# A state-space layer with a feed-forward layer: the scans of a block in two pairs

**Profile.** How to read it: one execution, slowest core, us unless ns; L and a number is a source line. 1 busy time by engine, 2 the same in 40 slices (tenths; PEclk the granted TensorE clock), 3 DMA queues, 4 the chain that set the end, 5 groups by cost and what they waited for, 6 DMA issues and landing times.

```text
span 1780.8 us, 33313 instructions
## 1 busy us (share of the span) xinstructions
PE 1730.7 (97%) x8672; PEld 1308.7 (73%) x8672; DVE 1313.5 (74%) x2040; ACT 992.6 (56%) x1985; POOL 540.7 (30%) x460
## 2 busy tenths in 40 slices
PE   7899999999999999999999999999999999999998
PEld 6677777777777777777777777777777777688876
DVE  6887888688868886888688868886888688872235
ACT  5455765476547654765467546754676467532221
POOL 2554343134313431343134313430443134210000
PEclk9899999999999999999999999999999999899999
DMA  4125543054305440544044404440444054202100
GB/s 154 59 89 163 129 126 101 19 129 125 101 18 130 124 102 17 130 123 103 15 130 122 107 15 129 122 107 15 123 114 123 14 129 113 75 26 70 46 24 35
DMA packets 175610, 160.06 MB, mean 90 GB/s; under 512 B 68896, under 2 KB 151072, under 8 KB 175392
## 3 DMA queue, kind: packets, MB, share of 16 engines
q1 hardware_dynamic: 175520, 159.22, 33.5%
HBM read 150.23 MB, written 8.91 MB: 89 GB/s over the span
## 4 chain that ended last, share of the span: by engine, by line
PE 81%; issue 5%; DVE 2%; ACT 1%; POOL 1%; DVEq 0%; ACTq 0%; POOLq 0%
PE ip L997 45%; PE ip L1144 19%; PE yp L1094 10%; PE ip L1201 3%; PE tr L1072 3%; DVE red L837 1%; POOL work L377 1%; PE yp L1137 1%; ACT df L510 0%; ACT df L508 0%; DVE work L746 0%; ACT work L483 0%; ACT yt_hi L518 0%; DVE m_sb L784 0%; ACT wo_hi L532 0%
## 5 line engine op out<-in xcount | busy, mean ns | idle before, releaser
L997 PE MATMUL ip<-x_hi,w_hi 128*128 128x512 f32 x1264 | 528.0, 418 | 1.8 <-DVE xc L687 1.7
L997 PE MATMUL ip<-x_hi,w_lo 128*128 128x512 f32 x1264 | 502.9, 398 | 0.0
L997 PE MATMUL ip<-x_lo,w_hi 128*128 128x512 f32 x1264 | 500.5, 396 | 0.0
L687 DVE SCALAR_TENSOR_TENSOR xc<-ip,prm,xc 128x510 f32<-128x510 f32 (+2 forms) x432 | 320.2, 741 | 165.5 <-ACT xc L437 164.4
L997 PEld LDWEIGHTS ip<-x_hi,w_hi 128*128 128x128 f32 x1264 | 238.0, 188 | 90.1 <-issue 42.2
L784 DVE SCALAR_TENSOR_TENSOR m_sb<-df,g_sb 128x384 f32<-128x384 f32 x512 | 277.0, 551 | 19.1 <-issue 16.2
L997 PEld LDWEIGHTS ip<-x_hi,w_lo 128*128 128x128 f32 x1264 | 238.8, 189 | 57.0
L997 PEld LDWEIGHTS ip<-x_lo,w_hi 128*128 128x128 f32 x1264 | 239.8, 190 | 47.4
L508 ACT ACTIVATE df<-cum_i,neg_cum_j 128x256 f32<-128x256 f32 x512 | 239.3, 467 | 22.3 <-issue 17.4
L437 ACT ACTIVATE xc<-ip,prm 128x512 f32<-128x512 f32 x144 | 112.0, 777 | 231.6 <-PE ip L997 218.8
L1094 PE MATMUL yp<-m_sb,xs 128*64 128x256 f32 (+1 forms) x2048 | 225.0, 341 | 14.6 <-DVE m_sb L784 14.6
(11 more groups left out here) (113 smaller groups left out, 2085.9 us busy)
## 6 DMA issues: line engine op xcount, KB each, us to landing
w_raw<-in_pack SPq DMA_DIRECT2D x64, 514.5 KB, 3.6
wo_raw<-out_pack SPq DMA_DIRECT2D x64, 257.0 KB, 3.5
cum_i<-cum_scratch SPq DMA_DIRECT2D x128, 128.0 KB, 2.3
cum_i<-cum_scratch SPq DMA_DIRECT2D x128, 112.0 KB, 2.3
cum_i<-cum_scratch SPq DMA_DIRECT2D x128, 96.0 KB, 2.2
cum_i<-cum_scratch SPq DMA_DIRECT2D x128, 80.0 KB, 2.2
cum_i<-cum_scratch SPq DMA_DIRECT2D x128, 64.0 KB, 2.3
g_scratch<-work SPq DMA_DIRECT2D x8, 768.0 KB, 3.6
```

The lines of the kernel that those rows point to most:

```text
L687: dve.scalar_tensor_tensor(o[:, :, s:], i[:, :, :L - s], prm[:, par, col + 3 - s:col + 4 - s], o[:, :, s:], ALU.mult, ALU.add).then_inc(co ...
L997: last = pe.matmul(bank, r(w[:, par, at:at + P]), r(x[:, c, q * HALF:(q + 1) * HALF]), start=(n == 0), stop=(n == 3 * KC - 1))
```

**Starting point.**

| | before |
|---|---|
| time, median of 3 runs | 1785.26 us |
| the profiled execution's own time | 1782.65 us |
| its span | 1780.8 us |
| PE busy | 1730.7 us (97%) |
| DVE busy | 1313.5 us (74%) |
| ACT busy | 992.6 us (56%) |
| POOL busy | 540.7 us (30%) |
| granted TensorE clock, mean | 0.992 |
| projections, L997, on the chain that ended last | 45% of the span |
| output projection, L1144, on that chain | 19% |
| scans, L1094, on that chain | 10% |
| transpositions, L1072, on that chain | 3% |
| "issue" on that chain | 5% |

**Reference program.**

```python
zxbcdt = hidden_states @ in_proj_w.T                 # gate 8192, x 8192, B and C 8*128 each, dt 128
xBC = silu(causal_conv4(xBC) + conv_b)
dt = softplus(dt + dt_bias); xs = x * dt[..., None]
# per head (128 heads of 64, 8 groups), chunked in the reference, same as over the whole sequence:
#   y[i] = sum_{j<=i} (C_i . B_j) * exp(cum_i - cum_j) * xs[j]  + D * x[i]
y = y * silu(gate)
y = group_rms_norm(y) * norm_w                       # 8 groups of 1024
return y @ out_proj_w.T
```

**Patch.**

`m_sb` gets eight slots, one for each of the block's eight masked matrices, instead of four used in turn. TensorE's order within a block becomes unit 0, unit 1, scan 0, scan 1, unit 2, turn 0, unit 3, turn 1, scan 2, scan 3. ScalarE and VectorE get an order to go with it. In the burst the sum-of-squares matmul moves from the start of an odd chunk to its last quarter, and the first `square` moves into the group's last block.

```diff
-        m_sb = sb("m_sb", [P, 4, SC])
+        m_sb = sb("m_sb", [P, 8, SC])
 # ScalarE, one block
                 decay(k, 0)
+                decay(k, 1)
                 act.wait_ge(wo_in[par], (k - par) * 8 + 16)
...
                     x_tap0(k + 1, 0, nxt)
-                decay(k, 1)
...
                 if ahead == 2:
                     split_hi(k + 11, nxt)
                 if ahead:
+                    x_tanh(k + 1, 1, nxt)
+                decay(k, 3)
+                if ahead:
                     gate_tanh(k + 1, 0, nxt)
-                decay(k, 3, heads=(0,))
-                if ahead:
-                    x_tanh(k + 1, 1, nxt)
-                decay(k, 3, heads=(1,))
                 if last:
                     y_hi(g, 0)
+                    y_hi(g, 1)
+                    square(g, 0)
                 if ahead:
                     gate_tanh(k + 1, 1, nxt)
-                if last:
-                    y_hi(g, 1)
 # VectorE, one block
-                for b in (1, 2):
-                    if ahead:
-                        x_tap(k + 1, b - 1, 1, nxt)
-                        if b == 2:
-                            x_silu(k + 1, 0, nxt)
-                    score(k, b, 0)
-                    if ahead:
-                        x_tap(k + 1, b - 1, 2, nxt)
-                    score(k, b, 1)
-                    if ahead:
-                        x_tap(k + 1, b - 1, 3, nxt)
+                score(k, 1, 0)
+                if ahead:
+                    x_tap(k + 1, 0, 1, nxt)
+                score(k, 1, 1)
+                if ahead:
+                    x_tap(k + 1, 0, 2, nxt)
+                    x_tap(k + 1, 0, 3, nxt)
+                    x_tap(k + 1, 1, 1, nxt)
+                    x_silu(k + 1, 0, nxt)
+                    x_tap(k + 1, 1, 2, nxt)
+                score(k, 2, 0)
+                if ahead:
+                    x_tap(k + 1, 1, 3, nxt)
+                score(k, 2, 1)
+                dve.wait_ge(wo_in[par], (k - par) * 8 + 16)
+                y_skip(k, 0, par)
+                if ahead:
+                    x_silu(k + 1, 1, nxt)
+                score(k, 3, 0)
                 if ahead:
                     x_times_dt(k + 1, 0, nxt)
-                score(k, 3, 0)
-                dve.wait_ge(wo_in[par], (k - par) * 8 + 16)
-                if last:
-                    y_skip(k, 0, par)
-                if ahead:
-                    x_silu(k + 1, 1, nxt)
                 score(k, 3, 1)
                 if ahead:
                     gate(k + 1, 0, nxt)
                 if not last:
-                    y_skip(k, 0, par)
                     gate(k + 1, 1, nxt)
 # VectorE, burst
+                sum_squares(0)
                 if not final:
                     gate(g * GB + GB, 1, 0)
-                sum_squares(0)
 # TensorE, one block
             def one(k, par, g, ahead=True):
+                for j in range(2):
+                    pe.wait_ge(out_free, g * TT + (j + 1))
+                    if ahead:
+                        unit(k + 10, par, j)
                 pe.wait_ge(ms_done, g * TT + 1)
-                for b in range(BATCH):
-                    if b < 2:
-                        pe.wait_ge(out_free, g * TT + (b + 1))
-                    if b > 0:
-                        scan(k, b - 1, par)
-                    if ahead:
-                        unit(k + 10, par, b)
-                        if b >= 2:
-                            turn(k + 1, b - 2, 1 - par)
-                scan(k, BATCH - 1, par)
+                scan(k, 0, par)
+                scan(k, 1, par)
+                if ahead:
+                    for q in range(2):
+                        unit(k + 10, par, 2 + q)
+                        turn(k + 1, q, 1 - par)
+                scan(k, 2, par)
+                scan(k, 3, par)
 # TensorE, burst
-                    if c % 2 == 1:
-                        pe.wait_ge(red_done, g * TT + (t + 2))
-                        pe.wait_ge(ms_done, g * TT + (t + 1))
-                        pe.matmul(yp[:, 0, SS + t:SS + t + 1], red[:, :], ones[:, 0:1], start=True,
-                                  stop=True).then_inc(ss_done, 1)
...
+                        if c % 2 == 1 and (i, n) == (3, 0):
+                            pe.wait_ge(red_done, g * TT + (t + 2))
+                            pe.wait_ge(ms_done, g * TT + (t + 1))
+                            pe.matmul(yp[:, 0, SS + t:SS + t + 1], red[:, :], ones[:, 0:1], start=True,
+                                      stop=True).then_inc(ss_done, 1)
```

More of the change, by code:

```diff
@@ L540, in one, with square @@
                 if ahead:
+                    x_tanh(k + 1, 1, nxt)
+                decay(k, 3)
+                if ahead:
                     gate_tanh(k + 1, 0, nxt)
-                decay(k, 3, heads=(0,))
-                if ahead:
-                    x_tanh(k + 1, 1, nxt)
-                decay(k, 3, heads=(1,))
                 if last:
                     y_hi(g, 0)
+                    y_hi(g, 1)
+                    square(g, 0)
                 if ahead:
                     gate_tanh(k + 1, 1, nxt)
-                if last:
-                    y_hi(g, 1)
+            def square(g, t):
+                act.wait_ge(red_done, g * TT + (t + 1))
+                act.activation(sq[:, :, :], y_sb[:, :, t * P:(t + 1) * P], ACT.Square).then_inc(sq_done, 1)
             def burst(g, final=False):
[L554 to L558, removed]
                 if final:
@@ L564, in burst @@
                         y_hi(g, 2 * t + 2)
-                        square(t + 1)
+                        square(g, t + 1)
                         y_hi(g, 2 * t + 3)
@@ L783, in score @@
                 dve.wait_ge(exp_done, k * 8 + (u + 1))
-                dve.scalar_tensor_tensor(m_sb[:, u % 4, :], df[:, u % 2, 0:SC], 1.0, g_sb[:, b, :],
+                dve.scalar_tensor_tensor(m_sb[:, u, :], df[:, u % 2, 0:SC], 1.0, g_sb[:, b, :],
                                          ALU.min, ALU.mult).then_inc(m_done, 1)
@@ L789, in y_skip @@
                 x = x_act[:, par, q * HALF:(q + 1) * HALF]
-                dve.wait_ge(diag_done, k * 4 + (2 * q + 4))
+                dve.wait_ge(diag_done, k * 4 + (2 * q + 6))
                 dve.scalar_tensor_tensor(x, x, wo_raw[:, par, HID + 1:HID + 2], yp[:, q, :],
@@ L984, in _ @@
         def _(pe):
-            pe.sem_inc(diag_done, 2)
+            pe.sem_inc(diag_done, 4)
             pe.sem_inc(out_done, FIRST)
@@ L1095, in scan @@
                                          xs[:, par, 2 * b + j, h * HD:(h + 1) * HD],
-                                         m_sb[:, (2 * b + h) % 4, cols], start=(j == 0), stop=(j == 1),
+                                         m_sb[:, 2 * b + h, cols], start=(j == 0), stop=(j == 1),
                                          skip_group_check=True)
```

**Predicted.** The prediction took TensorE's own length, with its idle time around the scans, to bound the time. From 1785 it took 29 (blocks), 10 (group starts) and 4 (sum-of-squares wait), added 6 of new waiting: 1748 us, range 1732 to 1770.

**Effect.** The edit cost 1.0% of the run time.

The kernel after takes 1803.53 us (median of 4 runs, 1803.18 to 1804.09) against 1785.35 us for the kernel before (median of 4 runs): ratio 1.0105, 95% interval 1.009 to 1.012. It is slower by 18 us.

What follows compares the result with a forecast made beforehand.

Steps and rivals of the forecast that it cites:

- the sum-of-squares matmul sits three quarters into its chunk, which should hide about 4 of its 5.6 us of waiting: In the burst: the later sum-of-squares matmul was to hide about 4 of its 5.6 us of waiting, taking 4 us off.
- TensorE sets the pace where the change acts: In a block of 16.08 us TensorE is busy for 16.08, VectorE 13.34, ScalarE 11.46, so TensorE's own length sets the time.
- a merged scan saves 0.35 us, the transposition gives back 0.25, net 0.45 a block: In the blocks: two merged scans save 0.70 us, the first transposition gives back about 0.25; over 64 blocks 29 us saved.
- 0.1 us of new waiting a block: In the blocks: adjacent projection units and the third unit's wait for first-half taps add about 0.1 us each, 6 us.
- ten us go at the group starts: At new groups: the first scan comes one unit (2.8 us) later, removing about 10 of 14.6 us waiting for masked matrices.
- The rival: In the blocks: VectorE's and ScalarE's new order puts scores or taps on the path, 0.7 us a block, 1795 us; slower 0.04.

**Why the prediction was wrong.**

**The main cause.** The change was forecast to save 37 us and cost 18, and the difference is one moved matmul. With the sum-of-squares matmul put back at the head of the odd chunk, and all else of the change kept, the kernel took 1767.61 us instead of 1803.53; with that matmul moved alone in the old kernel it took 1822.39 us instead of 1784.98. Its late place closes a loop between TensorE and VectorE that takes 6.52 us a step of the burst (two chunks of the output projection), where TensorE's own work is 5.85 us. Seven of the eight bursts lose 5.46 us each.

**Step: "the sum-of-squares matmul sits three quarters into its chunk, which should hide about 4 of its 5.6 us of waiting". This is the step that failed.** It looked only at what the matmul waits for and not at who waits for it. The wait for the reduction did go, 5.6 us, but the late place was not needed for that: with the matmul at the head of the odd chunk and the other edits kept, 1.2 us were left of it. And VectorE's `ms` waits for this matmul, and behind it in VectorE's fixed order stand both low parts of the output operand, the reduction and the accumulation. Moving the matmul nine matmuls later moved all that too: VectorE's idle time ahead of `ms` went from 1.10 to 2.58 us a step, and the next odd chunk started late by what was over. In the trace after, 4.31 us on VectorE's side of the loop and 2.21 us of nine matmuls are 6.52, more than 5.85. The trace of before would have told it too: 0.31 us from the matmul to `ms`, then 0.16, 0.69, 2.00, 0.74 and 0.68 us of VectorE's work, 4.6 us end to end (an estimate, a little long, as these instructions overlap), with the nine matmuls 6.8. By the rows of after, the loop with six matmuls is 5.82 us, and the kernel with the matmul there took 1764.63 us, the lowest of all variants, with a step of 5.83.

**Step: TensorE sets the pace where the change acts.** Right for the blocks, where before it was busy 16.08 of 16.08 us. In the burst it was busy all the time too, and that hid how near VectorE's loop was: 4.31 us on VectorE's side leave room in a step of 5.85 us for six matmuls ahead of the sum of squares, not for nine.

**Step: a merged scan saves 0.35 us, the transposition gives back 0.25, net 0.45 a block.** Too small in sum, and the split was wrong: a block without waits takes 15.37 us instead of 16.08, which is 0.71. By the starts of the matmuls the two pairs save 0.52 us, 0.26 for each merged scan and not 0.35. The transposition that moved between two units gives nothing back: it takes 0.35 us there and took 0.53 ahead of a scan, so it saves 0.18. That 0.71 is twice the 0.35 of the forecast is chance. The Trainium skill, "TensorEngine Tiling (Array Packing)", section Key Properties, says that a change of the tiling mode drains TensorE. The rows agree: 0.36 us of load idle ahead of a 128x64 scan behind 128x128 units and 0.17 us behind it, none between two scans, and none around a transposition between two units, which is 128x128 like them.

**Step: 0.1 us of new waiting a block.** Too small. The later blocks take 15.85 us, so the waits cost 0.48 us of the 0.71. The wait that was named came: TensorE's third unit waits for the taps (17.9 us in all, 0.2 and 0.36 in turn). So did one that was not in the sum: in every other block the last scan waits for a masked matrix (0.24 us of idle weight loads). VectorE is busy 27.70 of 31.69 us in two blocks, with a fixed order. With the new order of the blocks alone, and the burst as before, the kernel took 1769.22 us against 1784.98, a gain of 15.8 us where 29 less 6 were forecast for the blocks and 10 more for the group starts.

**Step: ten us go at the group starts.** They didn't: the wait for masked matrices stayed (14.6 us before, 16.2 after), because it moved to the second scan. A term was missing beside it: TensorE's granted clock. Behind these waits it fell to 0.50 for 3.4 us, at two of six group starts before, at four after, and at all six with the sum-of-squares matmul put back; before the change a group with such a stretch took 1.5 us longer. ScalarE now makes the second sequence's decays first; these wait for VectorE's scores, which start 2.7 us late behind the burst, and the first tap waits behind the decays though its unit is long done. With that tap put ahead again, and the sum-of-squares matmul at the head of its chunk, the second scan's wait fell from 1.82 to 0.49 us and the clock stayed at 1.00 at all six. But seven blocks then took 112.6 us and not 110.4, nothing was left there of what the pairs saved, and the kernel took 1766.19 us against 1767.61, no difference that can be told from zero.

**The rival** of the prediction, the new orders putting scores and taps on the path and 1795 us, named waits that came, but not the cause of the loss: without the late matmul they leave a gain of 17 us. Its sum does not come out either: 0.7 us in each of 64 blocks and the 29 us given back are 74 us on top of 1748, so 1822 us; 1795 is near the sum without the 29.

**What to carry to other kernels.**

Before an instruction is moved later to hide its wait, list who waits for it, and add up the loop that it closes with the in-order engine behind it, starts to starts; a busy 100% on one engine does not tell how near the loop is. Moving it in part (here to half of the chunk, 5.82 us of loop under 5.85 of work) can hide the wait for nothing. Where small matmuls of another tile shape stand between large ones, put them side by side, here 0.26 us for each merged scan, and the transpositions beside matmuls of their own shape, here 0.18 us, but count what the other engines' fixed order can deliver in the shorter time. And look at the granted clock behind a wait of TensorE: here waits of about 2 us were often followed by 3.4 us at half clock, which added about 1.5 us to what the wait cost.

**What was not expected of the hardware.**

VectorE's busy time rose from 1313.5 to 1360.4 us with the same 2040 instructions. It lies in the SiLU; the group in the page of after:

```profile
L691 DVE SCALAR_TENSOR_TENSOR work<-work,xc 128x512 f32<-128x512 f32 x160 | 177.9, 1112 | 5.0 <-ACT work L442 2.2
```

Before it had a mean of 797 ns (127.5 us), so 50 us came here. In the timeline of after the slow ones stand beside GpSimd's low part of the weights (rows of the two engines):

```profile
618.11 1.82 DVE L691 SCALAR_TENSOR_TENSOR work<-work,xc 128x512 f32<-128x512 f32 x1
```

```profile
616.97 2.40 POOL L313 TENSOR_TENSOR w_lo<-w_raw,w_hi 128x1024 fp32r<-128x1024 f32 x1 [3.94 <-ACT w_hi L419]
```

The SiLU ends at 619.93, 0.56 us after GpSimd's subtraction ends at 619.37, though an undisturbed one takes 0.69. This is regular. In the kernel after, 66 of the 160 SiLUs start under that subtraction; they take 1.41 to 2.85 us, and each ends 0.55 us after it, while the 79 that meet no GpSimd instruction take 0.68 to 0.69. In the kernel before, 58 started under it too, but 31 of them in its last 0.07 us and 24 in its last 0.5. The 62 masked-matrix instructions that start under the subtraction take their usual 0.55 us; one of their two operands (`df`) lies in PSUM, the memory that TensorE writes, where the SiLU has both in SBUF, the memory of the other tiles.

GpSimd's small power in the burst (`inv`) shows it the other way round: 0.55 us before, 0.96 us after, where it starts while VectorE makes a low part. The Trainium skill, "SBUF — State Buffer", section "SBUF: two separate sides", says that VectorE, with two inputs in SBUF, and a GpSimd instruction that reads SBUF take turns at a port pair, which the one that starts first holds for its whole length while the other blocks. The rows agree with that, except one kind: before the change a low part starts 0.30 us into that 0.55 us power and takes its usual 0.69.

What this costs a block was not tried. It does show that a new order on one engine can move it under another's long instructions, and how VectorE's longer SiLUs (50 us in all) bear on the waits for the taps stays open.
